# Projections in blocks of 128 rows, split maxima, and one block for three stages: a token, attention and feed-forward tower on one core

## The chip, the cores and the metric

One of the cores of a Trainium2 chip runs the whole kernel. The metric is the device time of one execution in microseconds (us). TensorE multiplies matrices, VectorE (DVE), ScalarE (ACT) and GpSimd (POOL) compute elementwise, and SyncE (SP) issues DMAs. Each engine works through its own instruction list in order and meets the others only through semaphores.

## The reference

```python
tok = wte[ids]                                   # 16 x 512 tokens, 192 wide
Q = _ln(tok, ln_w, ln_b) @ W_proj.T ; V = tok @ W_val.T      # 8 heads of 64
trace = 0.99 * trace0 + 0.1 * einsum(Q[:-2], V[2:]) / (B * (S - 2))
h = (Q shifted by one token, times trace, per head) @ W_out.T
z = _layernorm(h)                                # attention, 12 heads of 16
q, k, v = split(z @ w_qkv)
p = softmax(q @ k.T * 192 ** -0.5)
h = h + (p @ k) @ w_out                          # the values are the keys
z = _layernorm(h)                                # feed-forward, 768 hidden
h = h + gelu(z @ W0.T + b0) @ W1.T + b1          # W0, W1 masked and mixed
```

## The kernel before

Three stages follow each other, each in a block of its own, which every engine leaves before any enters the next. In the token stage (L258 to L493) GpSimd gathers the token rows, VectorE normalises them, TensorE sums a 192x192 product over all tokens and folds all weights up to h into one matrix M, while VectorE mixes the masks of the feed-forward weights (mix, L181). In the attention stage (L648 to L1271) the engines share a hand-written order of 24 steps a batch (STEPS): in sequence(b) TensorE computes the scores of batch b, ScalarE takes their exponential, and in the gaps stand the maxima of batch b+1, the outputs of b-1, and h, layer norm and projection of batch b+2. A loop of five turns holds two batches each; before it come sequence(-1) (maxima only, MAX_ALONE) and two single batches, behind it four.

Row maxima are taken so that the exponential stays in range: max_scores (L1069) multiplies 128 queries with all keys of a head into one of two banks of PSUM, and VectorE reduces it (maxima, L950), 48 times a batch. max_transpose (L1077) turns the maxima into rows in two lots, heads 0 to 7 at step 17 and heads 8 to 11 at step 0 of the next batch, max_rows (L957) on VectorE writes them negated and split in two bf16 parts, and load_max (L682) puts these into two further rows of the queries; the keys have ones there, so that the scores come out less their maximum. MAX_AT tells how many maxima stand in each of five places of a step.

For nearly full precision, q and k are split into three bf16 parts stacked to 96 rows. The layer norm output z is turned by TensorE (z_transpose, L1047) into two chunks of 96 rows, with ScalarE copying the high fp32r part and VectorE the low rest (z_low). project (L1053) makes four blocks of 96 output rows (q, q, k, k), with six products of 96 rows each, at steps 8, 10, 11 and 12. ScalarE copies each block and casts its first part (x_copy, L828), GpSimd subtracts (split, L766), VectorE casts the second part (middle, L945), GpSimd takes the third, and SyncE stores the parts and loads them back stacked (load_stacks). Most small products go through bank 7 of PSUM (mb), so each waits for the copy of the one before.

In the feed-forward stage (L1274 on) TensorE runs sequence(n): five up() of batch n, the transposes of n+1, the sixth up(), and four down() of batch n-1. An up() is five products of full height (W0_USES); a down() is twelve. VectorE does the sums, statistics and variances of batch n+2 (ffn_variances), result 0, ffn_low of n+1 in three pieces, results 1 to 3, and the normalisation; a down() waits for the result two before it. GpSimd takes the root for the deviations, six low parts (low_act) and the residual with the bias.

## Time and profile before

| | |
|---|---|
| time, median of 3 runs | 1303.77 us (1300.87 to 1303.87) |
| the profiled execution | 1300.54 us, its span 1298.8 us |
| PE busy | 1175.0 us (90%), 6516 instructions |
| DVE busy | 940.0 us (72%) |
| ACT busy | 724.4 us (56%) |
| POOL busy | 423.6 us (33%) |
| mean DMA rate | 87 GB/s |

Times in rows are us from the start of the span; PE is TensorE's products, PEld its weight loads, SPq SyncE's DMA queue. Records of products overlap, since each contains the latency of the array: the pace at which they are issued is read from the difference of two starts. In brackets stands how long the engine stood idle before an instruction, and what released it.

### The profile page before, as it was taken

The numbers are of one execution on the slowest core, as the hardware profiler recorded it, in microseconds if no ns is written. First come the engines' busy times: TensorE is split into PE (matmuls) and PEld (weight loads), VectorE is DVE, ScalarE is ACT, GpSimd is POOL, SyncE is SP. The second block draws the span as 40 slices with busy tenths as digits, with TensorE's granted clock in tenths as the row PEclk, the third lists the DMA queues.
The fourth block names the chain that finished last, engine by engine and source line by source line (L and its number), as shares of the span: only waits on it lengthen the run. The fifth ranks groups of instructions, "written<-read, shape, count | busy, mean of one in ns | idle before, by whom it ended". The sixth has DMA issues, their size and how long they took to land. (4 is left out here: it accounts for less than half of the span.)

```text
span 1298.8 us, 21611 instructions
## 1 busy us (share of the span) xinstructions
PE 1175.0 (90%) x6516; PEld 659.4 (51%) x6516; DVE 940.0 (72%) x1997; ACT 724.4 (56%) x991; POOL 423.6 (33%) x375
## 2 busy tenths in 40 slices
PE   2885578999999999999999999999998789999998
PEld 1873323344444444444444444444423378888888
DVE  5875468887778787777878778777874267777773
ACT  0661212666666666666666666666657555555552
POOL 7753441212202212023021220221201067666674
PEclk8997656999999999999999999999999989999999
DMA  6216342224153241442423414323223022222211
GB/s 180 80 49 206 92 119 82 63 72 123 50 123 92 68 133 49 97 110 60 122 77 69 122 50 120 96 70 117 58 66 93 25 73 76 83 78 83 82 49 37
DMA packets 95553, 113.43 MB, mean 87 GB/s; under 512 B 14321, under 2 KB 82640, under 8 KB 95504
## 3 DMA queue, kind: packets, MB, share of 16 engines
q1 hardware_dynamic: 91536, 103.38, 27.8%
q0 software_dynamic: 3968, 9.44, 2.6%
q8 instruction: 25, 0.41, 0.1%
q14 instruction: 24, 0.20, 0.1%
HBM read 65.97 MB, written 44.04 MB: 85 GB/s over the span
## 5 line engine op out<-in xcount | busy, mean ns | idle before, releaser
L954 DVE TENSOR_REDUCE mx<-ps 128x1 f32<-128x512 f32 x768 | 514.5, 687 | 151.3 <-PE ps L1074 147.1
L855 ACT ACTIVATE wide<-ps 128x1024 f32<-128x1024 f32 x384 | 382.4, 1025 | 84.1 <-PE ps L1091 81.2
L1104 PE MATMUL ps<-wide,kaug 128*32 128x512 f32 x1536 | 203.1, 604 | 1.1 <-ACT wide L855 1.1
L771 POOL TENSOR_TENSOR rest<-x,part 96x1024 f32<-96x1024 f32 x32 | 68.2, 2132 | 301.1 <-ACT part L836 301.1
L1074 PE MATMUL ps<-k_even,q_even 96*128 96x512 bf16 x384 | 156.7, 413 | 9.1 <-DVE mx L954 8.5
L1074 PE MATMUL ps<-wide 96*128 96x512 bf16 x384 | 147.5, 386 | 3.4 <-DVE mx L954 2.9
L1336 ACT ACTIVATE wide<-ps,b 128x512 f32<-128x512 f32 x96 | 67.8, 707 | 114.5 <-PE ps L1398 114.5
L1398 PE MATMUL ps<-zc,w0c 128*128 128x512 f32 x480 | 120.3, 404 | 6.5 <-PEq L1271 3.7
L763 POOL TENSOR_TENSOR rstd<-ve,half 128x2 f32<-128x2 f32 x32 | 24.0, 749 | 307.2 <-DVE ve L928 307.0
L1308 POOL TENSOR_TENSOR act_lo<-wide,act_hi 128x512 fp32r<-128x512 f32 x96 | 120.9, 1298 | 0.0
L1408 PE MATMUL ps<-w1c,act_hi 128*128 128x384 f32 x384 | 112.6, 362 | 7.9 <-DVE z_or_y L1365 4.2
L1091 PE MATMUL ps<-wide 98*128 98x512 bf16 x384 | 113.9, 379 | 2.9 <-ACT wide L855 2.9
L1091 PE MATMUL ps<-q_even,k_even 98*128 98x512 bf16 x384 | 115.5, 382 | 0.0
L1074 PEld LDWEIGHTS ps<-k_even,q_even 96*128 96x128 bf16 x384 | 37.1, 99 | 137.9 <-DVE mx L954 78.7
L1398 PEld LDWEIGHTS ps<-zc,w0c 128*128 128x128 f32 x480 | 90.7, 194 | 25.0 <-issue 3.9
L1074 PEld LDWEIGHTS ps<-wide 96*128 96x128 bf16 x384 | 36.8, 96 | 130.0 <-DVE mx L954 70.4
L1410 PE MATMUL ps<-w1c,act_lo 128*128 128x192 f32 x384 | 96.1, 250 | 0.0
L1408 PEld LDWEIGHTS ps<-w1c,act_hi 128*128 128x128 f32 x384 | 72.0, 188 | 11.8 <-DVE z_or_y L1365 5.8
L1058 PE MATMUL ps<-zT_hi,wqk_hi 96*96 96x512 f32 x128 | 72.0, 563 | 4.0 <-DVE zT_lo L942 2.8
L776 POOL TENSOR_TENSOR part<-rest,part 96x1024 bf16<-96x1024 f32 x32 | 68.0, 2125 | 23.0 <-DVE part L948 23.0
L1410 PEld LDWEIGHTS ps<-w1c,act_lo 128*128 128x128 f32 x384 | 73.3, 191 | 0.6
L834 ACT COPY x<-ps 96x512 f32<-96x512 f32 x64 | 37.3, 582 | 60.4 <-PE ps L1058 60.4
(150 smaller groups left out, 1736.4 us busy)
## 6 DMA issues: line engine op xcount, KB each, us to landing
parts_d<-part SPq DMA_DIRECT2D x48, 384.0 KB, 3.4
wide<-parts_d SPq DMA_DIRECT2D x288, 64.0 KB, 2.6
q_even<-parts_d SPq DMA_DIRECT2D x144, 64.0 KB, 2.8
k_even<-parts_d SPq DMA_DIRECT2D x144, 64.0 KB, 2.7
h_d<-h SPq DMA_DIRECT2D x16, 384.0 KB, 2.4
y_d<-z_or_y SPq DMA_DIRECT2D x16, 384.0 KB, 2.7
lnxb<-lnx_d SPq DMA_DIRECT2D x15, 383.2 KB, 4.0
lnx_d<-wide POOLq DMA_DIRECT2D x8, 384.0 KB, 11.0
```

The source lines that it names most:

```text
L771: pool.tensor_tensor(rest[:, 2 * w:2 * w + 2, :], x[:, 2 * w:2 * w + 2, :], part[0][:, 2 * w:2 * w + 2, :], ALU.subtract).then_inc(p_rest, 1)
L776: pool.tensor_tensor(part[2][:, 2 * w:2 * w + 2, :], rest[:, 2 * w:2 * w + 2, :], part[1][:, 2 * w:2 * w + 2, :], ALU.subtract).then_inc(p ...
L855: act.activation(E[:, u % 2, s % 4, :, :], ps[:, 2 * (s % 2):2 * (s % 2) + 2, :], ACT.Exp, scale=SCALE).then_inc(a_exp, 1)
L954: dve.tensor_reduce(mx[:, k % NT, k // NT:k // NT + 1], ps[:, 4 + k % 2, :], AX_X, ALU.max).then_inc(v_mx, 1)
L1058: last = pe.matmul(ps[0:C, bank, :], w[:, k, c * C:(c + 1) * C], zp[:, k, :], start=(k == 0 and j == 0), stop=(k == 1 and j == 2))
L1074: pe.matmul(ps[:, 4 + k % 2, :], qs[par][0:ST, h, t * P:(t + 1) * P], ks[par][0:ST, h, :], start=True, stop=True).then_inc(t_mx, 1)
L1091: last = pe.matmul(ps[:, 2 * (s % 2) + i, :], ks[par][0:ROWS, h, t * P:(t + 1) * P], qs[par][0:ROWS, h, :], start=True, stop=True)
L1104: last = pe.matmul(ps[32 * j:32 * j + 32, 6, :], kaug[par][:, t, 4 * (u // 2) + j, :], E[:, u % 2, j, i, :], start=(t == 0), stop=(t == NT ...
L1308: pool.tensor_tensor(act_lo[k][:, m, :], act_s[k][:, m, :], act_hi[k][:, m, :].bitcast(F32), ALU.subtract).then_inc(f_lo, 1)
L1398: last = pe.matmul(ps[:, (2 * k + m) % 4, :], w0c[:, w, m * P:(m + 1) * P], zc[k][:, z_part, :], start=(j == 0), stop=(j == len(W0_USES) - 1))
L1408: pe.matmul(bank, act_hi[k][:, m, t * P:(t + 1) * P], w1c[:, m, :, :].rearrange("p a e -> p (a e)"), start=(m == 0), stop=False)
L1410: last = pe.matmul(bank[:, 0:D], act_lo[k][:, m, t * P:(t + 1) * P], w1c[:, m, 0, :], start=False, stop=(m == HC - 1))
```

## The change

Six things are changed. (1) w_qkv's columns for q and k are taken in three blocks of 128 (PROJECT_AT has three steps). z is turned into a chunk of 128 rows and one of 64, and the low part of the second chunk lies under its high part, so that a block takes five products of full height (USES), as the feed-forward stage does. Copies, splits and casts go by three pieces of 128 rows; the keys come out of two transposes of 128 rows. (2) The 48 maxima are placed anew: step 3 gets one, step 12 loses one; in sequence(-1) the first block before step 17 has 20. (3) The maxima are negated in the reduction. Instead of max_rows behind the transposes, VectorE splits the columns ahead of them (split_max, at step 16 and at the end of the sequence), and ScalarE copies the turned rows (m_copy). (4) The three blocks become one: each engine goes on from stage to stage, with three further waits. (5) In the feed-forward stage w0c has four pieces, ffn_low two operations, and VectorE's order is low parts, then results with sums, statistics and variances between them. (6) GpSimd there does its low parts ahead of the deviations.

```diff
-PROJECT_AT = (8, 10, 11, 12)
+PROJECT_AT = (8, 10, 11)
...
+SPLIT_MAX_AT = (17, 16)
+MIDDLE_AT = (12, 13, 14)
...
-MAX_AT = [(int(s != KEYS_AT[0]), int(s in VALUES_AT + (LAST_VALUES_AT,)), int(s in VALUES_AT + (LAST_VALUES_AT,)),
-           int(s in H0_AT + PROJECT_AT + OUT_AT), int(s in PROJECT_AT + (SUMS_AT[1] - 2,))) for s in range(STEPS)]
+MAX_AT = [(1, int(s in VALUES_AT + (LAST_VALUES_AT,)), int(s in VALUES_AT + (LAST_VALUES_AT,)),
+           int(s in H0_AT + PROJECT_AT + OUT_AT), int(s in PROJECT_AT + (PROJECT_AT[2] + 1, SUMS_AT[1] - 2))) for s in range(STEPS)]
...
-MAX_ALONE = [(0, 0, 0, 2, 2) if s in PROJECT_AT else (0, 0, 0, 0, 16 * (abs(s - EARLY_MAX_AT) == 1))
+MAX_ALONE = [(0, 0, 0, 2, 2) if s in PROJECT_AT else (0, 0, 0, 0, {EARLY_MAX_AT - 1: 20, EARLY_MAX_AT + 1: 16}.get(s, 0))
...
-W0_USES = [(0, 0), (1, 1), (2, 2), (3, 0), (4, 1)]
...
+KEY_HEADS = [(0, 4), (4, NH)]
+LOW_PLACES = [(0, 2, P), (P // 2, 1, P // 2)]
+USES = [(0, 0), (0, 2), (1, 0), (2, 1), (3, 1)]
...
-        def ffn_variances(dve, n, k):
+        def ffn_sums(dve, n, k):
             dve.wait_ge(f_ld[k], 16 * (n - k) + 32)
             wait(dve, f_hb, NT * (n - 1))
             wait(dve, f_z, NT * n)
             dve.tensor_tensor(hs[k], hin[k], yin[k], ALU.add).then_inc(f_h, 1)
+
+        def ffn_statistics(dve, n, k):
             dve.wait_ge(f_h, n + 1)
             for t in range(NT):
                 dve.bn_stats(st3[:, t, :], hs[k][:, t, :]).then_inc(f_st, 1)
+
+        def ffn_variances(dve, n):
...
-            half_p = P // 2
-            dve.wait_ge(f_zh, 2 * n + 2)
-            for to, (at, c) in zip(((half_p, 1), (0, 2), (half_p, 2)), ((0, 0), (half_p, 0), (0, 1))):
-                dve.tensor_tensor(zc[k][to[0]:to[0] + half_p, to[1], :], ps[at:at + half_p, 4 + c, :],
-                                  zc[k][at:at + half_p, c, :].bitcast(F32), ALU.subtract).then_inc(f_zl, 1)
...
+            for c, (at, to, rows) in enumerate(LOW_PLACES):
+                dve.wait_ge(f_zh, 2 * n + c + 1)
+                dve.tensor_tensor(zc[k][at:at + rows, to, :], ps[0:rows, 4 + c, :], zc[k][0:rows, c, :].bitcast(F32),
+                                  ALU.subtract).then_inc(f_zl, 1)
...
-                for w in range(2):
-                    pool.wait_ge(a_hi, 4 * n + 2 * w + 2)
-                    wait(pool, v_mid, 2 * n)
-                    pool.tensor_tensor(rest[:, 2 * w:2 * w + 2, :], x[:, 2 * w:2 * w + 2, :],
-                                       part[0][:, 2 * w:2 * w + 2, :], ALU.subtract).then_inc(p_rest, 1)
-                for w in range(2):
-                    pool.wait_ge(v_mid, 2 * n + w + 1)
+                for c in range(3):
+                    pool.wait_ge(a_hi, 3 * n + c + 1)
+                    wait(pool, v_mid, 3 * n)
+                    pool.tensor_tensor(rest[:, c, :], x[:, c, :], part[0][:, c, :], ALU.subtract).then_inc(p_rest, 1)
+                for c in range(3):
+                    pool.wait_ge(v_mid, 3 * n + c + 1)
                     wait(pool, d_pt[2], 16 * n)
-                    pool.tensor_tensor(part[2][:, 2 * w:2 * w + 2, :], rest[:, 2 * w:2 * w + 2, :],
-                                       part[1][:, 2 * w:2 * w + 2, :], ALU.subtract).then_inc(p_lo, 1)
-
-
+                    pool.tensor_tensor(part[2][:, c, :], rest[:, c, :], part[1][:, c, :], ALU.subtract).then_inc(p_lo, 1)
+
+
+            pool.wait_ge(t_m, 5)
...
+            def m_copy(n, lot):
+                act.wait_ge(t_mt, 2 * n + lot + 1)
+                wait(act, d_m[lot], 32 * n)
+                act.copy(mrow[lot][:, :], mb[0:2 * (LOTS[lot][1] - LOTS[lot][0]), :]).then_inc(a_m, 1)
...
+                        if s == LATE_MAX_AT:
+                            m_copy(b, 1)
...
+                    if s == EARLY_MAX_AT and not last:
+                        m_copy(b + 1, 0)
...
-            def middle(n, w):
-                dve.wait_ge(p_rest, 2 * n + w + 1)
+            def middle(n, c):
+                dve.wait_ge(p_rest, 3 * n + c + 1)
                 wait(dve, d_pt[1], 16 * n)
-                dve.tensor_copy(part[1][:, 2 * w:2 * w + 2, :], rest[:, 2 * w:2 * w + 2, :]).then_inc(v_mid, 1)
+                dve.tensor_copy(part[1][:, c, :], rest[:, c, :]).then_inc(v_mid, 1)
 
             def maxima(n, k):
                 dve.wait_ge(t_mx, MAXIMA * n + k + 1)
-                if k % (8 * NT) == 0:
-                    wait(dve, t_mt, 2 * n - 1 + k // (8 * NT))
                 dve.tensor_reduce(mx[:, k % NT, k // NT:k // NT + 1], ps[:, 4 + k % 2, :], AX_X,
-                                  ALU.max).then_inc(v_mx, 1)
-
-            def max_rows(n, lot):
-                rows, heads = mrow[lot], LOTS[lot][1] - LOTS[lot][0]
-                dve.wait_ge(t_mt, 2 * n + lot + 1)
-                wait(dve, d_m[lot], 32 * n)
-                dve.tensor_scalar(rows[:, 0, :], mb[0:heads, :], -1.0, None, ALU.mult).then_inc(v_mh, 1)
+                                  ALU.max, negate=True).then_inc(v_mx, 1)
+
+            def split_max(n, lot):
+
+                lo, hi = LOTS[lot]
+                dve.wait_ge(v_mx, MAXIMA * n + NT * hi)
+                wait(dve, t_mt, 2 * (n - 1) + lot + 1)
+                dve.tensor_copy(mhi[lot][:, :, :], mx[:, :, lo:hi]).then_inc(v_mh, 1)
                 dve.wait_ge(v_mh, 2 * n + lot + 1)
-                dve.scalar_tensor_tensor(out=rows[:, 1, :], in0=mb[0:heads, :], scalar=-1.0, in1=rows[:, 0, :],
-                                         op0=ALU.mult, op1=ALU.subtract).then_inc(v_m, 1)
+                dve.tensor_copy(mparts[lot][:, :, 0, :], mhi[lot][:, :, :]).then_inc(v_mp, 1)
+                dve.tensor_tensor(mparts[lot][:, :, 1, :], mx[:, :, lo:hi], mhi[lot][:, :, :],
+                                  ALU.subtract).then_inc(v_mp, 1)
...
+                        if place == 0 and s == SPLIT_MAX_AT[main] and not last:
+                            split_max(b + 1, 0)
...
-                            if s in (PROJECT_AT[1] + 2, PROJECT_AT[3] + 3) and front:
-                                middle(b + 2, (s - PROJECT_AT[1]) // 3)
+                            if s in MIDDLE_AT and front:
+                                middle(b + 2, MIDDLE_AT.index(s))
...
+                if not last:
+                    split_max(b + 1, 1)
...
-                for j, (w, zp) in enumerate(((wqk_hi, zT_hi), (wqk_hi, zT_lo), (wqk_lo, zT_hi))):
-                    last = pe.matmul(ps[0:C, bank, :], w[:, k, c * C:(c + 1) * C], zp[:, k, :],
-                                     start=(k == 0 and j == 0), stop=(k == 1 and j == 2))
+                for j in ((0, 1, 2), (3, 4))[k]:
+                    w, z_part = USES[j]
+                    last = pe.matmul(ps[:, bank, :], wqk_c[:, w, c * P:(c + 1) * P], zc0[:, z_part, :],
+                                     start=(j == 0), stop=(j == len(USES) - 1))
                 if k == 1:
...
-                    last = pe.transpose(mb[:, t * C:(t + 1) * C], x[:, 2 + c, t * P:(t + 1) * P], ident[0:C, 0:C])
+                    last = pe.transpose(mb[:, t * P:(t + 1) * P], x[:, 1 + c, t * P:(t + 1) * P], ident[:, :])
...
-                lo, hi = LOTS[lot]
-                pe.wait_ge(v_mx, MAXIMA * n + NT * hi)
+                heads = LOTS[lot][1] - LOTS[lot][0]
+                pe.wait_ge(v_mp, 4 * n + 2 * lot + 2)
                 for t in range(NT):
-                    last = pe.transpose(mb[0:hi - lo, t * P:(t + 1) * P], mx[:, t, lo:hi], ident[:, :])
+                    last = pe.transpose(mb[0:2 * heads, t * P:(t + 1) * P],
+                                        mparts[lot][:, t, :, :].rearrange("p r h -> p (r h)"), ident[:, :])
                 last.then_inc(t_mt, 1)
 
...
+            pe.wait_ge(c_m, 7)
...
         @block.gpsimd
         def _(pool):
+            token_gpsimd(pool)
+            attention_gpsimd(pool)
...
             def sequence(n, k, ahead=2):
+                for m in range(HC):
+                    low_act(n, k, m)
                 if ahead > 1:
                     ffn_deviations(pool, n + 2)
-                for m in range(HC):
-                    low_act(n, k, m)
                 if ahead > 0:
...
+            pool.wait_ge(t_pv, 6 * B)
...
             def sequence(n, k, first=False, norms=True):
-                if norms:
-                    ffn_variances(dve, n + 2, k)
-                if not first:
-                    result(n - 1, 1 - k, 0)
                 ffn_low(dve, n + 1, 1 - k)
-                if not first:
-                    for t in range(1, NT):
+                for t in range(NT):
+                    if not first:
                         result(n - 1, 1 - k, t)
+                    if norms and t == 0:
+                        ffn_sums(dve, n + 2, k)
+                    if norms and t == 1:
+                        ffn_statistics(dve, n + 2, k)
+                    if norms and t == 2:
+                        ffn_variances(dve, n + 2)
                 if norms:
                     ffn_normalise(dve, n + 2, k)
 
-            ffn_variances(dve, 1, 1)
```

## Rows read from the trace of the kernel before

**Rows 1.** Busy time by stage: window, its length, each engine (instructions), clock, DMA, GB/s.

```profile
112.90:211.80 98.90, 61.52 (x159) 28.62 (x160) 58.26 (x110) 14.91 (x28) 37.98 (x18) 0.55 0.39 116
...
313.05:944.81 631.76, 619.43 (x3505) 276.07 (x3505) 501.45 (x913) 408.29 (x542) 118.51 (x72) 1.00 0.33 90
```

**Rows 2.** Costliest groups, twelve steady batches, 313.05 to 944.81 (busy, mean ns | idle before).

```profile
L954 DVE TENSOR_REDUCE mx<-ps 128x1 f32<-128x512 f32 x577 | 388.7, 687 | 114.8 <-PE ps L1074 112.4
...
L771 POOL TENSOR_TENSOR rest<-x,part 96x1024 f32<-96x1024 f32 x24 | 51.2, 2132 | 227.8 <-ACT part L836 227.8
```

**Rows 3.** Timeline, TensorE, two products of the fourth projection: start, us, instruction.

```profile
447.41 0.39 PE L1058 MATMUL ps<-zT_lo,wqk_hi 96*96 96x512 f32 x1
447.64 0.40 PE L1058 MATMUL ps<-zT_hi,wqk_lo 96*96 96x512 f32 x1
```

**Rows 4.** Timeline, TensorE and its weight loads, steps 0, 3 and 5.

```profile
418.75 0.30 PEld L1081 LDWEIGHTS ps<-ident,mx 128*4 128x4 f32 x4 [0.56 <-DVE mx L954]
...
427.30 0.54 PE L1066 MATMUL ps<-ident,x 96*128 96x96 f32 x4 [0.21 <-ACT h L820]
...
429.95 0.64 PE L1050 MATMUL ps<-ident,z_or_y 128*96 128x128 f32 x4 [0.18 <-DVE z_or_y L937]
```

**Rows 5.** Timeline, VectorE, small operations of norm in step 2.

```profile
426.21 0.25 DVE L926 BATCH_NORM_AGGREGATE mv<-st 128x2 f32<-128x6 f32 x2 [0.15 <-DVE st L923]
426.49 0.17 DVE L928 TENSOR_SCALAR ve<-mv 128x2 f32<-128x2 f32 x1
```

**Rows 6.** Timeline of the opening: TensorE, VectorE, ScalarE and GpSimd.

```profile
112.44 0.47 ACT L340 COPY M<-ps 96x384 f32<-96x384 f32 x1 [2.93 <-PE ps L491]
...
117.93 0.30 DVE L192 TENSOR_SCALAR c1b<-c1b,a 128x192 f32<-128x192 f32 x1
...
123.61 5.21 POOL L780 MEMSET k_even<- 2x6144 bf16 x1 [20.30 <-POOLq L202]
...
136.07 0.74 PE L1058 MATMUL ps<-zT_hi,wqk_hi 96*96 96x512 f32 x1 [1.39 <-DVE zT_lo L942]
...
144.73 1.46 PE L1041 MATMUL ps<-M,lnxb 96*128 96x192 f32 x8
...
163.85 0.74 PE L1058 MATMUL ps<-zT_hi,wqk_hi 96*96 96x512 f32 x1 [1.39 <-DVE zT_lo L942]
...
180.69 1.08 PE L1074 MATMUL ps<-k_even,q_even 96*128 96x512 bf16 x2
...
186.90 11.03 DVE L954 TENSOR_REDUCE mx<-ps 128x1 f32<-128x512 f32 x16
```

**Rows 7.** Timeline of the last stage: TensorE, VectorE and GpSimd.

```profile
1038.67 1.62 PE L1398 MATMUL ps<-zc,w0c 128*128 128x512 f32 x3 [3.67 <-PEq L1271]
...
1053.39 6.88 PE L1398 MATMUL ps<-zc,w0c 128*128 128x512 f32 x22 [2.79 <-DVE zc L645]
...
1146.87 0.44 PE L1408 MATMUL ps<-w1c,act_hi 128*128 128x384 f32 x1 [0.79 <-DVE z_or_y L1365]
...
1148.67 5.86 PE L1398 MATMUL ps<-zc,w0c 128*128 128x512 f32 x25
...
1175.45 2.12 DVE L645 TENSOR_TENSOR zc<-ps,zc 64x512 fp32r<-64x512 f32 x3
...
1181.08 5.33 DVE L621 TENSOR_SCALAR x<-x,mv,rstd 128x192 f32<-128x192 f32 x4
...
1183.12 2.31 POOL L1302 TENSOR_TENSOR wide<-wide,b 128x192 f32<-128x192 f32 x4
...
1196.22 4.08 PE L1398 MATMUL ps<-zc,w0c 128*128 128x512 f32 x17
```

**Rows 8.** Normalisation of the last stage, all instances: ns min/median/max, starts.

```profile
L621 DVE TENSOR_SCALAR x<-x,mv,rstd x32: 366/370/4497, 1024.3 to 1248.9; 128x192 f32<-128x192 f32 x32
L621 DVE TENSOR_SCALAR x<-wide,mv,rstd x32: 372/657/1446, 1047.0 to 1262.4; 128x192 f32<-128x192 f32 x32
```

**Rows 9.** Costliest groups of the page, GpSimd's low parts (busy, mean ns | idle before).

```profile
L1308 POOL TENSOR_TENSOR act_lo<-wide,act_hi 128x512 fp32r<-128x512 f32 x96 | 120.9, 1298 | 0.0
```

More of the change, by code:

```diff
@@ L892, in _ @@
                 zh_copy(0, c, bank=6 + c)
-            for c in range(4):
+            for c in range(3):
                 x_copy(0, c, bank=c)
@@ L1013, in _ @@
                 z_low(0, c, bank=6 + c)
-            middle(0, 0)
-            middle(0, 1)
+            for c in range(3):
+                middle(0, c)
             sequence(-1, 1, main=False, first=True)
@@ L1243, in _ @@
                 z_transpose(0, c, bank=6 + c)
-            for c in range(4):
+            for c in range(3):
                 for k in range(2):
@@ L1269, in _ @@
                 ffn_transpose(pe, 0, i)
-        attention.close()
         block = top.enter_context(nc.Block())
```

179 lines of the change are left out of this document (92 added, 87 removed).

## The prediction, made before the changed kernel was run

> **What bounds the kernel now.** I read the table of stages first. From 112.9 to 211.8 us TensorE is granted 0.55 of its clock, that is the lower level (1.2 GHz) most of the time, and is busy 62 of 99 us: an opening in which engines wait for one another. From 313.05 to 944.81 it is busy 619 of 632 us at the full clock, while VectorE has 501 us and ScalarE 408 [rows 1]. This stretch holds twelve equal batches (577 reductions are 12 x 48), so a batch takes 631.76 / 12 = 52.65 us, and TensorE's issue order is its bound [rows 1, 2]. Fourteen batches (b = 0 to 13) run this order with a projection in it. VectorE's 48 reductions of 687 ns are 33 us of each and come one by one behind TensorE, so it has slack on average and none where maxima stand close together. In the last stage a batch takes (1196.22 - 1148.67) / 3 = 15.85 us, and TensorE waits in it on VectorE [rows 7].
>
> **Steady attention, 14 batches.** A 96-row product of the projection is issued 0.23 to 0.24 us after the one ahead [rows 3]; 25 products of 128x128 against 512 columns in the last stage take 5.86 us with the last one's tail, 0.23 each [rows 7]. So height costs nothing, and 24 products becoming 15 give 9 x 0.24 = -2.16 us a batch. All of it lies on the path, as TensorE never stands long there. Against this stand four effects.
> - Step 3 gets a maximum, taken from step 12. TensorE stands 0.21 us in step 3 for the copy of h0, and the product slips into that; step 12 loses its 0.22 (it streams 512 columns as a projection product does, 0.23) [rows 3, 4]. But its reduction stands on VectorE ahead of norm(b+2, 1) and both normalise calls, and the z transposes of step 5 already wait for these [rows 4]. A reduction of 0.69 and some 0.1 for its later product: +0.78, less 0.22.
> - Step 0: the max transposes wait for the last reduction already (0.56 us at the weight load) [rows 4]. Now split_max stands between: a copy, a dependent copy and a subtraction on 128x16. The nearest rows are 128x2 operations, 0.17 alone, a pair in 0.25, 0.15 of gap where one depends on the other [rows 5]: 0.17 + 0.15 + 0.25 = 0.57, with the signal +0.60. Bounds are 0.4 and 1.0. The split at step 16 has steps of cover.
> - Steps 12 and 13: with the fourth projection gone, three reductions of 0.69 follow products some 0.2 to 0.6 us apart, and a middle() stands among them. The second maximum of step 12 finds its bank still read: +0.28. Bounds 0 and 0.8.
> - The key transposes stream 128 instead of 96 identity columns, +0.06 each, ahead of the wait at step 5 and hidden by it. If that wait is not there they cost 0.12.
>
> ScalarE loses one x_copy pair, a copy and a cast of 512 columns, and gains two m_copy of 512 columns; it stays near 65% busy [rows 1]. What queues behind m_copy is exp(1) and exp(18), and the scores that wait for these come a step later on TensorE, so I cost it at nothing; without that cover it would be twice a batch a copy of 512 columns, under the 0.69 that VectorE takes for as many [rows 2]. GpSimd's split goes from 4 x 2.13 to 6 operations of half the width, some 1.07 each, and is off the path [rows 2]. The two max_rows pairs that VectorE loses (each operation about one reduction) were covered by its slack, so are worth nothing here; load_max on SyncE waits for ScalarE's a_m now, and no queue behind it is late. Sum: -2.16 - 0.22 + 0.78 + 0.60 + 0.28 = -0.72 a batch, **-10 us** in all. With every wait absent it is (2.16 + 0.22 - 0.12) x 14 = -32, with each at its upper bound (0.78 + 1.0 + 0.8 against 2.38) +3. Batches 14 and 15 have only the step 0 wait, +1.
>
> **Opening.** Four parts, by the chain.
> - The border between token and attention stage: M is copied at 112.91, VectorE's last mixing operation ends at 118.23, and the attention stage starts at 123.61 [rows 6]. With one block TensorE starts h0_tiles(0) near 113 (its new wait is for c_m 7, that copy), and VectorE's norm(0) follows its own mixing at 118.3. But GpSimd's memset of the ones rows (5.21 us, 123.61) now waits for t_m 5 alone and starts at some 112.4, beside that mixing, which is full of scalar operations on SBUF. If it holds VectorE up, mixing ends near 123.4; GpSimd's part of norm(0) and the z transposes of batch 0 then come 5.4 us earlier than now, if not held 9.8 us. I take -5.4, since VectorE is seen held so below.
> - Batch 0's 24 products run from 136.07 to 144.73; 15 at the 0.43 us of the lower clock take 6.45: -2.2. Batch 1's run with maxima between them from 163.85 to 180.69, 16.84 us; three projections, each shorter by a product of 0.43, take 11.0: -5.8 [rows 6].
> - From the end of the projections until VectorE is free again takes 6.2 us in batch 1 (180.69 to 186.90) [rows 6]: copy, cast, GpSimd's rest (2.13), middle, with VectorE's cast kept waiting under GpSimd's next 2.13 [rows 2]. With halves of 1.07 it is 3.9: -2.3, and the same once more in batch 0, -2.4.
> - The four maxima that went with the projection join the first block of sixteen, 11.03 us for 16 [rows 6]: +2.7; two splits +1.2, two max_rows pairs ahead of reductions -0.9.
>
> Sum -5.4 - 2.2 - 5.8 - 4.7 + 3.0 = **-15 us**, from -8 (no border gained, VectorE held) to -20.
>
> **The border to the last stage.** TensorE's products start at 1038.67, 3.67 us after its last work, and the next batch's at 1053.39 after 2.79 us of waiting for the low parts [rows 7]. Now low parts are two operations, the first after the first high copy, which gives -1.7 at the start; and ffn_low(1) stands ahead of the sums and statistics of batch 2 on VectorE, which kept it 2.1 us. With 0.6 of earlier loads the second point moves by some -3 to -4. I take **-4**. Seven pieces of w0c instead of nine land far ahead of need.
>
> **Last stage, about 14 batches.** TensorE stands 0.79 us for the first results, since the three low operations (2.12 us) sit between result 0 and result 1 on VectorE [rows 7]. In the new order low comes first, two operations, and sums, statistics and variances are spread among the results; each piece, by estimate one reduction or two long, fits under a down() (1146.87 to 1148.67, 1.80). TensorE then needs 15.85 - 0.79 = 15.06 at most, less what the transposes wait for normalise today. The sums come later than now, when a load has long landed, but may meet GpSimd's last low_act. I take 0.8 x 14 = **-11**, from -4 to -17.
>
> Sum of all: -10 + 1 - 15 - 4 - 11 = -39. The profiled execution took 1300.5 us (span 1298.8), 0.25% below the median of the runs, 1303.8; 1303.8 - 39 gives **1264 us**.
>
> **GpSimd beside VectorE.** Four scalar operations of 0.37 us took 5.33 us at 1181.08 and ended 0.98 us after GpSimd's additions did (1183.12 + 2.31); the slowest of this buffer took 4.50. Those from the other buffer had a median of 0.66 and a longest of 1.45: they slipped in between GpSimd's instructions [rows 7, 8]. The Trainium skill (SBUF — State Buffer, "SBUF: two separate sides") says that the pair of ports common to both is locked for a whole instruction by whichever comes first. By that rule alone a wait would be one GpSimd instruction; the 4.50 us spans several, so the trace goes beyond it, and the 0.66 agrees. With the rule the sum stays as above; with the 4.50 it is the slower rival below. In the change the low parts of GpSimd come first and the deviations behind them. VectorE's normalise then starts at the moment when the residual additions start on GpSimd, with the next batch's six low_act (1.3 us each) right behind [rows 9].
>
> **Rivals.**
> - The waits do not appear, or overlap each other, and the opening's mixing is not held. Then -32, -19, -4, -14 and 0: 1235 to 1250. For it: three of the four waits are estimated to within half a microsecond. Against: steps 5 and 0 are already waits today [rows 4]. Chance 0.25.
> - Steady attention gains nothing, because the waits reach their upper bounds: 1264 + 10 to 13, with a weaker opening up to 1290. For it: VectorE takes 0.69 for each maximum and TensorE issues one in 0.22. Chance 0.15.
> - **Slower**: in every other batch of the last stage normalise is kept out until GpSimd's whole chain is done. TensorE's transposes are due 5.7 us into a batch, behind 25 products. The residual (2.31) starts some 1.0 us into it and six low_act of 1.3, which overlap a little, end near 10.8; normalise (four of 0.37) ends at 12.1 [rows 7 to 9], so TensorE stands 6.4 us, seven times: 1264 + 45 = 1309. It decides from 5.7 us a time on. For it the 4.50 us; against it, that the starved ones began in the middle of a GpSimd instruction, while here both begin together. Chance 0.10.
> - The merged block brings no overlap, as waits of the engines' own order keep the stages apart: 1264 + 5.4 + 1 = 1270. Chance 0.05.
>
> **How the numbers follow.** The forecast, 1250 to 1278, has 0.45 and is the likeliest. The range from 1236 to 1290 leaves out the slower rival (0.10) and about 0.05 of the tails; it takes in -63 and the upper bounds of the waits. Differences under about 0.3% (4 us) cannot be told from none. Slower by more: 0.07; within: 0.04; faster by more: 0.89.
>
> **What would show it.** In the profile after: a steady batch of about 51.9 us; 180 projection products in twelve batches in place of 288; the weight load of the late max transposes waiting 1.1 us instead of 0.56; the z transposes of step 5 waiting about 0.8. First scores near 197 instead of 211.8. GpSimd's memset beside longer mixing operations. In the last stage 15.0 us a batch and no wait of down() on a result. Wrong would be a batch of 50.5 (no new waits) or of 52.7 and more, and any single normalise over 4 us followed by idle TensorE.

## The result, and the profile after

The changed kernel takes 1280.97 us (median of 4 runs, 1280.39 to 1281.3) against 1303.05 for the kernel before on the same chip: a ratio of 0.9833, 95% interval 0.9818 to 0.9849, or -22.1 us. The forecast was -39 us. 1281 lies inside the range given, 1236 to 1290, and outside its likeliest part, 1250 to 1278. The profiled execution took 1280.39 us, its span is 20.1 us shorter than before. Busy times of the page:

```profile
span 1278.7 us, 21429 instructions
...
PE 1143.1 (89%) x6372; PEld 649.5 (51%) x6372; DVE 902.6 (71%) x2032; ACT 721.9 (56%) x991; POOL 402.5 (31%) x407
```

TensorE lost 32 us of busy time and the span only 20, so idle time of TensorE came in. The table of stages of the changed kernel (columns as in [rows 1]) shows where; the windows are cut at the late transposes of the maxima (L1095), the landmark that stood at 211.81, 260.78, 313.05, 944.81 and 990.70 before:

```profile
112.90:193.70 80.80, 48.99 (x141) 21.83 (x141) 61.17 (x117) 13.36 (x25) 36.06 (x22) 0.66 0.51 142
193.73:244.96 51.23, 46.85 (x240) 19.79 (x241) 40.15 (x78) 31.94 (x41) 8.43 (x8) 0.93 0.21 65
...
297.22:928.65 631.43, 599.19 (x3396) 268.80 (x3397) 494.76 (x949) 406.27 (x541) 100.32 (x96) 1.00 0.32 90
928.65:977.77 49.12, 42.65 (x243) 16.45 (x244) 37.07 (x60) 29.31 (x36) 4.51 (x3) 0.98 0.21 63
...
1097.45:1244.97 147.52, 147.52 (x862) 133.40 (x861) 89.80 (x240) 79.99 (x141) 108.91 (x111) 1.00 0.23 75
```

| stretch | forecast | before | after | difference |
|---|---|---|---|---|
| opening, to the first late transposes | -15 | 98.9 | 80.8 | -18.1 |
| batch 0 | -0.7 | 48.97 | 51.23 | +2.3 |
| batch 1 | -0.7 | 52.27 | 52.26 | 0.0 |
| twelve equal batches (2 to 13) | -8.6 | 631.76 | 631.43 | -0.3 |
| batch 14 | +0.5 | 45.89 | 49.12 | +3.2 |
| batch 15 and the border, to the transposes for batch 3 of the last stage | -3.5 | 85.39 | 90.17 | +4.8 |
| from there to the end | -11 | 222.7 | 210.8 | -12.0 |

Both ends came out a little better than forecast. The middle failed: the steady batch is 52.62 us where 51.9 was forecast and 52.65 stood before (52.7 and more would have been a sign of being wrong), and batch 14 and the stretch behind it, batch 15 and the border, cost 8 us where -3 was forecast.

**Inside a steady batch.** Timeline of the changed kernel in the batch that begins at 402.53: TensorE's waits, and VectorE and GpSimd ahead of them.

```profile
402.53 0.60 PE L1095 MATMUL ps<-ident,mparts 128*8 128x128 f32 x4 [0.63 <-DVE mparts L973]
414.48 0.66 PE L1063 MATMUL ps<-ident,z_or_y 128*128 128x128 f32 x4 [0.93 <-DVE z_or_y L946]
...
431.72 1.16 POOL L772 TENSOR_TENSOR rest<-x,part 128x512 f32<-128x512 f32 x1 [1.19 <-ACT part L836]
431.90 1.27 DVE L958 CAST part<-rest 128x512 bf16<-128x512 f32 x1
...
433.83 0.39 PE L1088 MATMUL ps<-wide 96*128 96x512 bf16 x1 [0.52 <-DVE mx L962]
...
454.74 0.17 DVE L970 CAST mhi<-mx 128x16 bf16<-128x16 f32 x1
454.94 0.17 DVE L972 CAST mparts<-mhi 128x16 f32<-128x16 bf16 x1
455.03 0.17 DVE L973 TENSOR_TENSOR mparts<-mx,mhi 128x16 f32<-128x16 f32 x1
```

The z transposes of step 5 wait 0.93 us (0.18 in [rows 4]), and the late transposes 0.63 behind three small operations of 0.17. Both were in the forecast. The third was not: the first middle() of a batch (L958 on VectorE) takes 1.27 us beside GpSimd's subtraction of 1.16, where the other two casts take 0.48 and 0.42, and a maximum's product in step 14 waits 0.52 for the reductions queued behind it. Measured as distances from the late transposes, against the same places before: the three projection blocks -0.6, step 12 -1.36 (with 0.3 of wait for its second maximum inside), step 5 +0.75, step 14 +0.68, the split +0.57: together +0.04, and the two batches differ by -0.03.

**Batch 14 and the border.** The same view at 973 us, and at 1036 us:

```profile
973.75 1.14 POOL L806 CAST w1c<-w 128x1152 fp32r<-128x1152 f32 x1
973.86 1.06 DVE L970 CAST mhi<-mx 128x16 bf16<-128x16 f32 x1
...
974.97 2.62 POOL L808 TENSOR_TENSOR w1c<-w,w1c 128x1152 fp32r<-128x1152 f32 x1
975.04 2.59 DVE L973 TENSOR_TENSOR mparts<-mx,mhi 128x16 f32<-128x16 f32 x1
...
977.77 1.01 PE L1095 MATMUL ps<-ident,mparts 128*8 128x128 f32 x4 [4.24 <-DVE mparts L973]
...
1037.65 6.22 POOL L1327 TENSOR_TENSOR act_lo<-wide,act_hi 128x512 fp32r<-128x512 f32 x5
1037.71 5.02 DVE L627 TENSOR_SCALAR x<-wide,mv,rstd 128x192 f32<-128x192 f32 x4 [1.14 <-POOL rstd L621]
1042.78 0.48 PE L636 MATMUL ps<-ident,x 128*128 128x128 f32 x1 [6.08 <-DVE x L627]
```

A subtraction of the maxima's split, 0.17 us in other batches, takes 2.59 beside GpSimd's subtraction of 2.62 for w1c, and TensorE stands 4.24 us. In the first batch of the last stage four normalise operations take 5.02 us beside GpSimd's low parts (1.25 before), and TensorE stands 6.08 us where it stood 1.32 before. It ran at the lower clock afterwards both times. The table by windows again, with the clock as the third figure from the end:

```profile
193.73:200.60 6.87, 6.51 (x19) 3.99 (x20) 3.31 (x5) 2.39 (x4) 0.00 (x0) 0.50 0.02 5
...
975.40:982.25 6.85, 4.48 (x22) 1.26 (x22) 2.23 (x1) 1.60 (x2) 2.19 (x1) 0.50 0.63 185
1019.80:1026.60 6.80, 6.52 (x22) 6.14 (x23) 0.00 (x0) 0.77 (x3) 0.00 (x0) 0.50 0.00 0
1040.30:1047.10 6.80, 4.32 (x14) 3.62 (x15) 4.76 (x5) 1.34 (x3) 3.57 (x3) 0.50 0.00 0
```

Batch 0 spends 6.87 us at 0.50 (1.2 GHz) where it spent 2.59 before; 4.3 us more at half pace are about 2.1 of its +2.3. Around the border to the last stage both kernels have such stretches, at other places: the changed one from 1019.8 to 1026.6, 1030.0 to 1033.4 and 1040.3 to 1047.1, the one before from 1037.0 to 1043.8 and 1054.1 to 1057.4.

### The profile page after: what moved, and what is told of

It reads as the page before. It is cut to its first block, busy times and chain, and to the rows that moved or that the text cites. A ratio compares the mean times of both kernels' runs of the same rounds, so it can differ in the third digit from the quotient of the medians.

```text
span 1278.7 us, 21429 instructions
## 1 busy us (share of the span) xinstructions
PE 1143.1 (89%) x6372; PEld 649.5 (51%) x6372; DVE 902.6 (71%) x2032; ACT 721.9 (56%) x991; POOL 402.5 (31%) x407
## 4 chain that ended last, share of the span: by engine, by line
PE 43%; issue 32%; DVE 9%; POOL 5%; ACT 2%; DMA 0%; POOLq 0%; DVEq 0%; SPq 0%; ACTq 0%
PE ps L1428 8%; PE ps L1119 7%; PE ps L1438 6%; PE ps L1088 6%; PE ps L1072 4%; PE ps L1106 4%; POOL part L776 3%; PE ps L1440 3%; DVE mx L962 3%; POOL rstd L764 2%; DVE part L958 1%; PE ps L1063 1%; PE ps L636 1%; PE ps L1140 1%; DVE zc L952 1%
## 5 line engine op out<-in xcount | busy, mean ns | idle before, releaser
L772 POOL TENSOR_TENSOR rest<-x,part 128x512 f32<-128x512 f32 x48 | 55.7, 1161 | 241.6 <-ACT part L836 241.6
L1428 PEld LDWEIGHTS ps<-zc,w0c 128*128 128x128 f32 x480 | 89.9, 192 | 22.1 <-issue 2.3
L1072 PE MATMUL ps<-zc,wqk_c 128*128 128x512 f32 x240 | 83.7, 472 | 4.1 <-DVE zc L952 2.8
L650 DVE TENSOR_TENSOR zc<-ps,zc 128x512 fp32r<-128x512 f32 (+1 forms) x32 | 22.0, 688 | 71.5 <-ACT zc L644 71.0
L776 POOL TENSOR_TENSOR part<-rest,part 128x512 bf16<-128x512 f32 x48 | 56.0, 1171 | 39.4 <-DVE part L958 39.4
```

What stands on the lines that cost most here:

```text
L776: pool.tensor_tensor(part[2][:, c, :], rest[:, c, :], part[1][:, c, :], ALU.subtract).then_inc(p_lo, 1)
L1072: last = pe.matmul(ps[:, bank, :], wqk_c[:, w, c * P:(c + 1) * P], zc0[:, z_part, :], start=(j == 0), stop=(j == len(USES) - 1))
L1428: last = pe.matmul(ps[:, (2 * k + m) % 4, :], w0c[:, w, m * P:(m + 1) * P], zc[k][:, z_part, :], start=(j == 0), stop=(j == len(USES) - 1))
```

## The experiments

Each is one edit of the changed kernel, at 1281 us, unless it says otherwise. All ratios are against the kernel before on the same chip. Differences in us are between medians of different sessions, in all of which the kernel before had 1302.2 to 1303.3.

### The middle of a steady batch

```diff
-MIDDLE_AT = (12, 13, 14)
+MIDDLE_AT = (10, 13, 14)
```

> Only edit to the changed kernel: the first middle(), VectorE's cast of the second part, moves from step 12 to step 10 (MIDDLE_AT = 10, 13, 14 for 12, 13, 14). Theory A: a steady batch gained 0.03 us instead of 0.72, because this cast meets GpSimd's subtraction for the third block of rows: at 431.90 it took 1.27 us instead of the 0.42 to 0.48 of the other two, and the product of step 14 then waited 0.52 us for the reduction behind it. At step 10 GpSimd is idle, the cast takes 0.45, and the batch falls from 52.62 to about 51.9: -0.7 x 14 = -10 us, 1271. Rival B: VectorE is crowded in steps 10 to 14 however the casts are placed, since three or four reductions follow one another there; then the wait only moves and the time stays within 3 us of 1281.

Measured: 1270.47 us, ratio 0.9756 (0.9738 to 0.9774), -10.5. Ten steady batches (347.92 to 867.33) take 51.94 us each, and no product of step 14 waits. Theory A holds for the size, and B falls. The rows of this run's timeline on VectorE correct its wording:

```profile
425.49 0.42 DVE L958 CAST part<-rest 128x512 bf16<-128x512 f32 x1
430.38 1.18 DVE L958 CAST part<-rest 128x512 bf16<-128x512 f32 x1
```

The second cast of the batch now meets GpSimd and takes 1.18. It stands in step 13, ahead of fewer maxima, and nobody waits. So the meeting was moved to where it costs nothing rather than removed. By the rows of the changed kernel, the cast's excess (1.27 - 0.42) is larger than the wait of 0.52 behind it. That the meeting makes this wait is argued from that; shown is that the place of the cast does, as no run took the meeting alone away.

The next run asks whether TensorE's issue order still is the bound; it leaves out one of the five products of each projection, the one with the low part of the weights.

```diff
-                for j in ((0, 1, 2), (3, 4))[k]:
+                for j in ((0, 1, 2), (3,))[k]:
...
-                                     start=(j == 0), stop=(j == len(USES) - 1))
+                                     start=(j == 0), stop=(j == len(USES) - 2))
```

> Only edit: each projection is four products instead of five (the last, of the low part of the weights, is left out, so q and k lack that part). Theory A: TensorE's issue order bounds the steady batch and its waits on VectorE only add to it: three products of 0.23 less are -0.7 a batch, x14 = -10 us, and some -1.3 in the opening: 1270. Rival B: in steps 8 to 14 VectorE's reductions set the pace, so products that go are replaced by waits, and this is where the expected gain of the nine removed products went: -3 us or less.

Measured: 1268.9, ratio 0.9739 (0.9716 to 0.9762), -12.1. A steady batch is (866.70 - 346.95) / 10 = 51.98, so three products are worth 0.65 and one 0.22. Theory A, and B falls: nine products removed were worth about 2.0 us a batch, all of it on the path. The gain came, and waits took it back.

### The maxima of steps 3 and 23

Three runs change the first two entries of one line, each in its own way: step 3's maximum to step 7, step 3's to step 17, step 23's to step 9.

```diff
-MAX_AT = [(1, int(s in VALUES_AT + (LAST_VALUES_AT,)),
+MAX_AT = [(int(s != KEYS_AT[0]), int(s in VALUES_AT + (LAST_VALUES_AT, 7)),
...
+MAX_AT = [(int(s != KEYS_AT[0]), int(s in VALUES_AT + (LAST_VALUES_AT, 17)),
...
+MAX_AT = [(int(s != STEPS - 1), int(s in VALUES_AT + (LAST_VALUES_AT, 9)),
```

> Only edit: step 3 gets no maximum, step 7 gets a second one. Theory A: the z transposes of step 5 wait 0.93 us for VectorE's normalisation, because a reduction of 0.69 stands ahead of it; the wait falls to about 0.2, and the product costs 0.22 in step 7 where it cost nothing in step 3: -0.75 + 0.22 = -0.5 a batch, x14 = -7 us, 1274. Rival B: the delay at step 5 is absorbed by the waits later in the batch (steps 12 to 14 wait on VectorE anyway, which is then no earlier): less than 2 us of change.

Measured: 1285.8, ratio 0.9865 (0.9844 to 0.9887), 5 us slower than the changed kernel; neither theory. TensorE's waits in this run:

```profile
415.38 0.65 PE L1063 MATMUL ps<-ident,z_or_y 128*128 128x128 f32 x4 [0.28 <-ACT kaug L842]
421.87 0.39 PE L1088 MATMUL ps<-wide 96*128 96x512 bf16 x1 [0.81 <-DVE mx L962]
```

Step 5 gave its 0.65 back as expected, but in step 7 and 8 VectorE takes three reductions in a row behind z_low, and the product of step 8 waits 0.81. The batch became 52.79. I had looked for a step with one maximum and not for idle time on VectorE. Hence the next run, whose step was chosen by that idle time:

> The maximum of step 3 goes to step 17 instead of step 7, all else as changed. Theory A: the wait at step 5 was a true cost of 0.65 a batch, and step 7 was a bad place only because VectorE had no room there (a product waited 0.81); at step 17 VectorE stands idle for 0.5 to 0.6 us ahead of each reduction, so the batch is -0.65 + 0.22 = -0.4 shorter, x14 = -6 us, 1275. Rival B: the waits of steps 12 to 14 take up what step 5 gives back, wherever the maximum goes: within 2 us of 1281.

Measured: 1270.69, ratio 0.9754 (0.9738 to 0.9771), -10.3; a steady batch is (868.10 - 348.70) / 10 = 51.94. Theory A, and better than its number: the product in step 17 costs nothing on the path, so the whole 0.68 stays. The wait at step 5 is a true cost, and the distances behind step 17 are unchanged to 0.01 us.

> Only edit: the maximum of step 23 goes to step 9, so that the last reduction of a batch is that of step 22 and split_max has a step of cover ahead of the late transposes. Theory A (the split costs 0.60 us a batch on the path, by the wait of 0.71 us at these transposes): the wait goes and with it 0.6 to 0.7 a batch, x15 = -9 to -10 us, 1271. Rival B: the wait moves on to the copies of the turned maxima or to VectorE in step 9, where a reciprocal and weights stand already: less than 3 us.

Measured: 1274.31, ratio 0.9781 (0.9762 to 0.98), -6.7. The late transposes wait less:

```profile
454.89 0.49 PE L1095 MATMUL ps<-ident,mparts 128*8 128x128 f32 x3 [0.29 <-DVE mparts L973]
```

But step 9 is another crowded step: everything behind it stands 0.42 later, so a steady batch gains only 0.19 (52.43). Up to the late transposes that open batch 14 that is 2.2 us (926.48 for 928.65); batch 14, where the wait behind it fell from 4.24 to 1.79, gives as much again. Between the theories: the split's wait is real, the place was bad.

### GpSimd beside VectorE in single places

```diff
             pool.wait_ge(t_qk, STEPS * (B - 1))
+            pool.wait_ge(t_mt, 2 * B)
             pool.memset(w0c[P // 2:P, 3, :].bitcast(F32), 0.0).then_inc(p_w0c, 1)
```

> Only edit: GpSimd's preparation of the last stage's weights (memset of w0c, copy and subtraction for w1c) waits for the last transposes of the maxima as well. Theory A: the subtraction of 2.62 us holds VectorE's three small split_max operations (2.59 and 1.06 us instead of 0.17 each) ahead of the last late transposes, which then wait 4.24 us, and TensorE falls to the lower clock behind that wait. Without the meeting the wait is about 0.7, as in other batches, and the 2 us that the lower clock costs in this batch go as well: -4 to -6 us, 1275 to 1277. Rival B: the wait is that of the copy and the reduction before it and has nothing to do with GpSimd: no change, 1281.

Measured: 1273.68, ratio 0.9781 (0.9763 to 0.9799), -7.3. VectorE's copies are back at 0.17, and the wait is 0.94; TensorE runs at the full clock behind it:

```profile
972.27 0.17 DVE L971 CAST mhi<-mx 128x16 bf16<-128x16 f32 x1
...
972.56 0.17 DVE L974 TENSOR_TENSOR mparts<-mx,mhi 128x16 f32<-128x16 f32 x1
...
972.87 0.60 PE L1096 MATMUL ps<-ident,mparts 128*8 128x128 f32 x4 [0.94 <-DVE mparts L974]
```

Theory A. Batch 14 gives 3.3 us (927.06 to 972.87), and from the late transposes behind it to the products of L1133 (here L1134, 993.01) are 20.1 us, as before the change, instead of 22.3: 5.5 together, inside the 4 to 6. Most of the rest of the profiled execution's 7.4 us lies in batch 0, far ahead of the edit: 49.42 us instead of 51.23, with the lower clock ending earlier. That part is luck of this execution.

```diff
             ffn_deviations(pool, 1)
+            pool.wait_ge(f_z, 2 * NT)
             sequence(0, 0)
```

> Only edit: in the last stage GpSimd waits for VectorE's normalisation of batch 1 before the first batch's low parts. Theory A: in the first batch four normalise operations take 1.31 us each, one GpSimd subtraction each (1.27), and TensorE stands 6.08 us, where it stood 1.32 before the change, when the deviations of batch 2 were ahead of the low parts; with the low parts held back normalise takes 1.25 in all: about -4 us, a little more with the lower clock that follows the stand: 1276. Rival B: the stand is due to the late load of the sums of batch 1 (they start 4.88 us after VectorE came free), and the low parts now come late for the first down(): less than 1.5 us of change.

Measured: 1278.31, ratio 0.9813 (0.979 to 0.9837), -2.7, which the interval hardly separates from nothing; the timeline does:

```profile
1038.19 1.25 DVE L627 TENSOR_SCALAR x<-wide,mv,rstd 128x192 f32<-128x192 f32 x4 [1.14 <-POOL rstd L621]
1039.49 1.09 PE L636 MATMUL ps<-ident,x 128*128 128x128 f32 x8 [2.33 <-DVE x L627]
```

Normalise is at 1.25 again and TensorE's stand fell from 6.08 to 2.33, which is near the 1.32 of before, where the sums of batch 1 came as late. The mechanism is A's: 3.75 us less of standing made the run 2.7 us shorter, where A gave 4 or more.

The reverse question is what the new order of GpSimd gives in the equal batches of this stage. This run takes the deviations ahead of the low parts again, in all batches:

```diff
+                if ahead > 1:
+                    ffn_deviations(pool, n + 2)
                 for m in range(HC):
                     low_act(n, k, m)
-                if ahead > 1:
-                    ffn_deviations(pool, n + 2)
```

> Only edit: in the last stage GpSimd takes the deviations ahead of the six low parts again, as the kernel before did in each batch; all else stays as changed. Theory A: the changed place of the deviations is what makes the first batch slow (+4 us by normalise beside low parts) and brings nothing in the equal batches, as no down() and no transposes wait there: 1277 to 1278. Rival B: the low parts ahead of the deviations are what freed TensorE of its waits (0.97 us a batch): with the old order the batch returns to 15.7, 1281 + 13 = 1294. Rival C: the old order brings back the long normalise operations of up to 4.50 us, hidden in the changed order of VectorE: within 2 us of 1281.

Measured: 1283.97, ratio 0.9855 (0.9832 to 0.9878), 3 us slower; none of the three theories gave that. A has the first batch right; its second half is wrong:

```profile
1107.64 6.39 POOL L1327 TENSOR_TENSOR act_lo<-wide,act_hi 128x512 fp32r<-128x512 f32 x5
1107.80 5.09 DVE L627 TENSOR_SCALAR x<-x,mv,rstd 128x192 f32<-128x192 f32 x4
...
1113.03 0.65 PE L636 MATMUL ps<-ident,x 128*128 128x128 f32 x4 [0.17 <-DVE x L627]
```

Normalise meets six low parts instead of the residual and takes 5.09 us instead of 2.39; the transposes then wait for it in every batch, and twelve batches take 181.32 us (15.11 each) against 14.75 in the changed kernel. So the new order is worth 0.36 a batch. The other 0.6 of the 0.97 that a batch gained is left to VectorE's order and the two low operations, which no run tried alone. The new order of GpSimd costs 2 to 3 us once, in the first batch.

Last, the memsets at the start of the attention stage, moved whole behind the splits of batches 0 and 1:

```diff
             pool.wait_ge(t_m, 5)
-            pool.memset(ks[0][ST:ROWS, :, :], 1.0).then_inc(g_ones, 1)
-            for k in range(2):
-                pool.wait_ge(g_ones, 1 + k)
-                pool.memset(kaug[k][:, :, :, HD:2 * HD], 1.0).then_inc(g_ones, 1)
-            pool.wait_ge(g_ones, 3)
...
             pool.wait_ge(p_lo, 6)
+            pool.memset(ks[0][ST:ROWS, :, :], 1.0).then_inc(g_ones, 1)
+            for k in range(2):
+                pool.wait_ge(g_ones, 1 + k)
+                pool.memset(kaug[k][:, :, :, HD:2 * HD], 1.0).then_inc(g_ones, 1)
+            pool.wait_ge(g_ones, 3)
```

> Only edit: GpSimd's first three memsets (ones rows and ones columns, 7.1 us) move from the start of the attention stage to behind its splits of batches 0 and 1. Theory A: the memset of 5.34 us at 112.52 held a single scalar operation of VectorE's mixing (5.28 us instead of 0.31), so mixing ends 5.0 us earlier without it, and everything up to the first scores follows: -4 to -5 us, 1276. Rival B: the memset, now beside the splits of the maxima and the casts of batch 1, holds VectorE there as long as it did before: within 1.5 us of 1281.

Measured: 1275.91, ratio 0.9789 (0.9762 to 0.9816), -5.1. In the changed kernel's timeline, a scalar operation of the mixing ran beside the memset:

```profile
112.52 5.34 POOL L780 MEMSET k_even<- 2x6144 bf16 x1 [9.10 <-PE ps L492]
...
112.69 5.28 DVE L195 TENSOR_SCALAR c1b<-c1b,a 128x192 f32<-128x192 f32 x1
```

and in this run it takes 0.31 and the z transposes of batch 0 come at 121.92 instead of 128.03:

```profile
112.57 0.31 DVE L195 TENSOR_SCALAR c1b<-c1b,a 128x192 f32<-128x192 f32 x1
```

Of these 6.1 us the first late transposes keep 3.8; the moved work meets the split of the first lot, whose transposes wait 3.15 instead of 1.41. The profiled execution was the longest of the four (1279.61), and by its end keeps 0.8 of the 3.8. Of the 3.0 it lost, 1.3 went in batch 0 (52.51 us for 51.23), which spent 9.5 us at the lower clock instead of 6.87, and batch 15 has a second such stretch (984.5 to 987.8). So theory A is shown for the opening and fits the median; how much of it lasts to the end varies from execution to execution (1272.8 to 1279.6).

### One block or three, and the edits together

The attention and token functions of each engine were put back into blocks of their own:

```diff
+        with nc.Block() as stage:
+            stage.sync(token_sync)
...
+        with nc.Block() as stage:
+            stage.sync(attention_sync)
```

> One part undone: the three stages stand in three blocks again, all else as changed. Theory A: the merged block brought 4.7 us in the opening (z transposes at 128.03 instead of 132.74) and some 1.5 at the last stage (first up() 2.8 instead of 4.3 us behind the last transposes): 1281 + 6 = 1287. Rival B: the merged block brought nothing, since the memset beside the mixing and the chain of the last batch take back what the overlap gives: within 2 us of 1281. Rival C: it brought what an undisturbed overlap would, 9.8 us in the opening alone: 1291 or more.

Measured: 1286.89, ratio 0.9874 (0.9852 to 0.9896), +5.9: theory A, by its total. In the profiled execution the first late transposes come 5.5 us later (199.18 for 193.73), and the first up() 3.74 us behind the last transposes instead of 2.80: 0.9 at the last stage where 1.5 was expected. Mixing runs undisturbed there and ends at 118.4, but TensorE enters the stage at 124.00, and the z transposes stand where they did before the change (132.74):

```profile
132.94 1.33 PE L1063 MATMUL ps<-ident,z_or_y 128*128 128x128 f32 x5 [3.85 <-DVE z_or_y L946]
```

> Four single edits together: the first middle() at step 10 (alone 1270.5), GpSimd's preparation of w1c behind the last transposes of the maxima (alone 1273.7), its first low parts behind the normalisation of batch 1 (alone 1278.3) and its first memsets behind the splits of batches 0 and 1 (alone 1275.9). Theory A: they lie in four different stretches (steady batches; batch 14; first batch of the last stage; opening), each a place where a GpSimd instruction held one of VectorE's ahead of something TensorE waited for, so their gains add: -10.5 - 7.3 - 2.7 - 5.1 = -25.6, 1255.4. Rival B: part of the gains is the lower clock of some batches that comes and goes with small shifts, so that they do not add: 1258 to 1264.

Here the edits of the middle(), of w1c, of the first low parts and of the memsets stand together. Measured: 1256.59, ratio 0.9636 (0.9612 to 0.9661), -24.4 against a sum of -25.6. The gains add.

And with the maxima of steps 3 and 23 moved to steps 17 and 20:

```diff
-MAX_AT = [(1, int(s in VALUES_AT + (LAST_VALUES_AT,)),
+MAX_AT = [(int(s not in (KEYS_AT[0], STEPS - 1)), int(s in VALUES_AT + (LAST_VALUES_AT, 17, 20)),
```

> The four edits, and the maxima of steps 3 and 23 go to steps 17 and 20, where VectorE stood idle for 0.5 to 0.6 us ahead of each reduction. Theory A: both waits of a steady batch go (0.93 to 0.28 at the z transposes, as with step 3 freed, and 0.71 to 0.2 at the late transposes), and their two products, 0.22 each, come onto the path in 17 and 20 where nothing waits on VectorE; the one of step 23 was on the path before: -0.65 + 0.22 - 0.5 = -0.9 a batch, x14 = -13 us below the run of the four edits, near 1243. Rival B: VectorE's reductions fill up in steps 17 to 22 and the waits come back there, as they did at step 7 (0.81): -4 us or less, 1251 or more.

Measured: 1249.28, ratio 0.9591 (0.9569 to 0.9613): 31.7 us below the changed kernel, 54 below the one before, the fastest of all. The steady batch is (851.87 - 340.53) / 10 = 51.13. Of what TensorE still waits for in one, each entry is under 0.3 us; the lines show three of these waits:

```profile
391.60 0.60 PE L1096 MATMUL ps<-ident,mparts 128*8 128x128 f32 x4 [0.20 <-DVE mparts L974]
400.14 0.65 PE L1081 MATMUL ps<-ident,x 128*128 128x128 f32 x4 [0.21 <-ACT h L820]
402.90 0.65 PE L1064 MATMUL ps<-ident,z_or_y 128*128 128x128 f32 x4 [0.28 <-ACT kaug L843]
```

Theory A has the batch right (-0.81 against 51.94 in the run of the four edits, forecast -0.9): both waits are gone and did not come back. The late transposes of batch 15 come at 948.60 instead of 960.94 and the span is 11.6 us shorter, near the 13 expected. But that compares the slowest execution of one run with the fastest of the other. The medians differ by 7.3, and 1249.3 lies nearer to B's 1251 than to A's 1243; each run's four times are spread over 4 to 5 us, so the gain is 7 to 12 us. A is right in the mechanism, and the time is not settled.

## Why the prediction was right and where it failed

- **What bounds the kernel**: right. TensorE's issue order is the bound and removing products pays: 0.22 each by the run with four products, 0.24 forecast.
- **Step 3's maximum**: right, +0.75 measured, +0.78 forecast. The runs that move it show the cost as real, 0.65 to 0.68.
- **The split ahead of the late transposes**: right, +0.57 for +0.60, its operations 0.17 each as [rows 5] have them.
- **Steps 12 and 13**: this is the step that failed. I gave +0.28 for a bank still being read, and that came (0.3). I counted "a middle() among them" at its undisturbed length. The 0.68 behind it is a term the sum lacked. GpSimd's operations, which I called off the path, now meet the cast: GpSimd stands idle for 1.19 us and starts the third subtraction (431.72) when ScalarE has cast the third block, and VectorE's first cast, placed in step 12, begins 0.18 behind it. In the kernel before, the cast (0.68 us at 448.91) was over ahead of the second subtraction (450.32). The run with the cast in step 10 gives the 0.68 back; that it is the meeting, and not the cast's place among the reductions, is argued. The upper bound of 0.8 for this step is passed by a little (0.3 + 0.68). 0.7 x 14 is 10 of the 17 us by which the forecast missed.
- **Batches 14 and 15, +1**: failed. The split moved VectorE operations on SBUF into the moment at which GpSimd prepares w1c. Before, the max_rows pair stood behind the transposes, where nothing of TensorE's waited at once. Cost 3.2 us in batch 14 and about 2 behind it, at the lower clock.
- **The border to the last stage, -4**: failed, +2.6 (the +4.8 of the table less the 2.2 of batch 15). The first up() comes 2.80 us behind the last transposes instead of 4.27, as forecast (-1.5 for -1.7). The second part turned round: GpSimd's low parts of batch 0 stand beside the normalisation of batch 1 (TensorE stands 6.08 us for 1.32), which puts the transposes 4 us later against the first up(); and the lower clock came earlier, over 6.8 us of products ahead of the first up(), where it covered 6.8 us from 1037.0 on before, partly idle. The last products and transposes ahead of the first up() took 2.7 us longer for it, more than the 1.5 gained there. The forecast had weighed this meeting in the equal batches alone.
- **Opening, -15**: right in its parts, -18.1 in all. The border gave -4.7 for -5.4, with the memset holding VectorE as taken; batch 0's products -3.1 for -2.2, as part of them now ran at the full clock, which is luck; the tails of batch 0 -3.1 for -2.4; batch 1's section and its tail, up to VectorE's first reduction behind it, -10.0 for -8.1; the larger block of maxima, splits and max_rows +2.8 for +3.0. Batch 0 gives 2.3 of it back at the lower clock, which the sum lacked.
- **Last stage, -11**: right in the size, -12.0; a batch is 14.75 us for 15.0, and no down() waits for a result. The batch before, by twelve of them (1070.38 to 1259.03), was 15.72 and not 15.85. Of the 0.97 gained, 0.36 came from GpSimd's new order, to which the forecast gave no price.
- **The rivals.** The first, without the waits, did not come: all of them stand in the rows. Of "steady attention gains nothing" the effect came, but by another wait than the three whose upper bounds it used, and with a stronger opening, so that 1281 lies in the faster half of its 1274 to 1290. It was given 0.15. The slower rival did not come: the longest normalise takes 1.32 us; in the equal batches it takes 0.65 beside a residual of 0.60. The merged block brings 5.9 us, so that rival is out too.

**The meeting of GpSimd and VectorE** stands at each failed step and at the memset, which was forecast. It is shown by the runs for w1c, the first low parts and the memset, and argued for steps 12 to 14. The pairs of the changed kernel are 5.28 beside 5.34, 2.59 beside 2.62, 1.31 beside 1.27, 1.27 beside 1.16, 0.65 beside 0.60: these scalar operations, casts and subtractions between SBUF tensors last about as long as the one GpSimd instruction beside them, and both take turns. Other VectorE operations do not. Layer norm's statistics keep their length beside the memset of 5.21 us in the kernel before (127.10), and they and an addition that reads PSUM and SBUF keep theirs (0.36 us, and 1.13 for four) beside low parts in the changed one:

```profile
127.10 0.62 DVE L923 BATCH_NORM_STATS2 st<-h 128x6 f32<-128x192 f32 x2 [8.86 <-ACT h L820]
...
1055.44 5.76 POOL L1327 TENSOR_TENSOR act_lo<-wide,act_hi 128x512 fp32r<-128x512 f32 x4
...
1057.52 0.36 DVE L1389 TENSOR_TENSOR h<-ps,h 128x192 f32<-128x192 f32 x1
...
1059.51 1.13 DVE L610 BATCH_NORM_STATS2 st<-wide 128x6 f32<-128x192 f32 x4
```

The Trainium skill (SBUF — State Buffer, "SBUF: two separate sides") has the port pair that the two engines share locked for a whole instruction by whichever starts first, and on VectorE's side only for operations in a 2-port performance mode or with two SBUF inputs. The pairs agree with the first part and the unchanged lengths with the second, though no row tells the mode of an operation. The 4.50 us of [rows 8] stays the exception that no run here explains. The one at 1181.08 began 0.47 us into a low part and ended only when GpSimd's additions were over; in the run with the deviations first, 64 operations are at most 1.36 us.

## What to carry to other kernels

When an edit moves one of VectorE's scalar operations, casts or subtractions on SBUF, or cuts GpSimd's work into other pieces, look up what GpSimd runs at that moment and price the operation at that instruction's length; do it for the first and the last turns of a stage separately from the equal ones. When work is moved to another step, choose the step by the idle time ahead of the consumer engine's instructions, and not by how few of them stand there: the same maximum cost 5 us at step 7 and gave 10 us at step 17. And removed TensorE products leave a net gain only if the waits on VectorE that come up behind them are moved too.

## What was not expected of the hardware

- A memset of two partitions (5.34 us) kept a scalar operation of 0.31 us on VectorE for 5.28 us; the operation next to it began with the next memset and took twice its time (0.96 us for about 0.52).
- A stand of TensorE can cost more than its length. The clock fell to 0.50 during 4.24 us of waiting, at 975.40, and stayed there until 982.25. Taking 3.3 us of that wait away gained 5.5 us up to 20 us behind it. In the last stage it did not: 3.75 us less of standing gained 2.7.
- The same chain of short waits at the end of batch 15 was followed by a stretch at the lower clock (1019.80 to 1026.60) in the changed kernel and by none at the same place before, where it came only behind the last transposes, at 1037.0. What decides it stays open.
- Batch 0 took 49.42, 51.23 and 52.51 us in three kernels that are alike there, since the lower clock ended at another place in each.
